# Products of an eight-core DLRM tower: one factor read from PSUM, low parts on GpSimd, x through a DRAM scratch

### Which function is being tuned?

```python
def _cin(x, Ws, bs):            # x: B, F=32, D=32
    h = x
    for i, (W, b) in enumerate(zip(Ws, bs)):     # O = 128, 128, 1
        z = jnp.einsum('bhd,bmd,ohm->bod', h, x, W.reshape(O, H, F))
        z = jax.nn.relu(z + b[None, :, None])
        h, direct = (z[:, :half, :], z[:, half:, :])   # last layer: direct = z
        directs.append(direct)
    return jnp.sum(jnp.concatenate(directs, axis=1), axis=-1)
...
h = jnp.concatenate([z, dense_ctx], axis=1)
h = jnp.maximum(h @ W_top1 + b_top1, 0.0)
h = jnp.maximum(h @ W_top2 + b_top2, 0.0)
y = h @ W_top3
```

### What does the change do?

- Of every product one factor is read from PSUM. hrep and the broadcast x (written into pz0 before layer 0 accumulates there) are copied to PSUM by ScalarE from the SBUF tiles that the DMA fills.
- VectorE makes all ten products of a step, some of them two slots at once (128 x 2048). The slots' fate stands in HOW: "p" is a product put into PSUM with its low part by VectorE, "g" a product in SBUF with its low part by GpSimd, "v" one in SBUF with its low part by VectorE, "w" one used whole. GpSimd makes no products.
- Two slots of ten are whole in steps 1 to 8, five in step 0, one in steps 9 to 14.
- x is written twice to a DRAM scratch x2, and each set of rotations is read from there in one DMA of 128 x 2048.
- The rest of x-x is done in two matmuls instead of three; pz0 and pV have one buffer each instead of two.
- 32 gathers are issued first (29 before), then 4 in each of steps 1 to 8.

```diff
...
-STREAM = [("L0", 0, 0), ("L1", 0, 0), ("L0", 1, 0), ("L1", 0, 1), ("L1", 1, 0), ("L1", 1, 1), ("L1", 2, 0), ("L1", 2, 1),
-          ("L1", 3, 0), ("L1", 3, 1)]
-MAKERS = ["vWvgvWvgvW"] * 10 + ["vWvgvgvggW"] * 5 + ["vgvgvWvW"]
...
-P_RING, PG_RING, PART_RING = 2, 4, 6
-XQ_RING = 3
-FIRST_GATHERS = 29
-STEP_GATHERS = [3, 4, 3, 4, 4, 4, 3, 3, 3, 4] + [0] * (NQ - 10)
...
+STREAM = [("L0", 0, 0), ("L0", 1, 0)] + [("L1", 2 * late + j, half) for late in range(2) for half in range(2)
+                                         for j in range(2)]
+HOW = {-1: "pv", 0: "pvwwpwwvpw", **{q: "pggwpggwpg" for q in range(1, 9)},
+       **{q: "pgggpggwgg" for q in range(9, 15)}, 15: "--gggggwpv"}
+PAIR_RING, PART_RING = 4, 6
+DIRECT_RING = 3
+HEAD_GATHERS = QUAD * GATHERS
+FIRST_GATHERS = 2 * HEAD_GATHERS
+STEP_GATHERS = [0] + [GATHERS] * 8 + [0] * (NQ - 9)
...
+        x2 = nc.dram_tensor("x2", (NQ, 2, F, T), F32, kind="Internal").ap()
...
+        XE, XL = sb("XE", [128, 2, 4, T]), sb("XL", [128, 2, 4, T])
...
+        P = sb("P", [128, PAIR_RING, 4, T])
         Phi, Plo = sb("Phi", [128, PART_RING, 2, T], F32R), sb("Plo", [128, PART_RING, 2, T], F32R)
-        PX = sb("PX", [128, T])
-        PXhi, PXlo = sb("PXhi", [128, 2, T], F32R), sb("PXlo", [128, 2, T], F32R)
-        direct = sb("direct", [128, 2, T])
+        PXhi, PXc = sb("PXhi", [128, T], F32R), sb("PXc", [128, 2, T], F32R)
...
-        pz0, pz1, pV = ps("pz0", [128, 2, T]), ps("pz1", [128, 2, T]), ps("pV", [128, 2, T])
-        pM = ps("pM", [128, 2, T])
...
+        pz0, pz1, pV = ps("pz0", [128, T]), ps("pz1", [128, 2, T]), ps("pV", [128, T])
+        hrep, pP = ps("hrep", [128, 2, T]), ps("pP", [128, 2, T])
...
+        def rotations_of(x):
+            tile, loaded = (XE, early_loaded) if x.u < 2 else (XL, late_loaded)
+            first = 2 * (x.u % 2)
+            return tile[:, x.q % 2, first:first + 2, :], loaded[x.q % 2], 16 * (x.q // 2 + 1)
+        def products_at(x):
+            if x.how == "p":
+                return pP[:, :, :]
+            first = 2 * (x.at % 2)
+            return P[:, x.pair % PAIR_RING, first:first + 2, :]
...
+            def write_head(c):
+                sp.wait_ge(xg_gathered[c], 16 * GATHERS)
+                for copy in range(2):
+                    to = bass.AP(tensor=x2.tensor, offset=(2 * c + copy) * F * T, ap=[[128, 128], [1, 128]])
+                    sp.dma_start(to, XG[:, c, :]).then_inc(x2_head[c], 16)
...
+            def load_early(q):
+                written(q)
...
+                of = bass.AP(tensor=x2.tensor, offset=2 * q * F * T, ap=[[T, F], [SHIFT_S * T, REP], [1, 4 * T]])
+                sp.dma_start(XE[:, q % 2, :, :], of).then_inc(early_loaded[q % 2], 16)
...
+                of = bass.AP(tensor=x2.tensor, offset=2 * q * F * T, ap=[[T, F], [0, REP], [1, T]])
+                sp.dma_start(xrepS[:, :], of).then_inc(xrep_loaded, 16)
...
-                nc.gpsimd.tensor_tensor(Pg[:, ring % PG_RING, :, :], pair,
-                                        hrep[:, x.q % 2, x.half, :].unsqueeze(1).broadcast_to([128, 2, T]),
-                                        ALU.mult).then_inc(made_g, 1)
...
+            def low_part(x):
+                pool.wait_ge(hi_ready, x.part)
+                r = (x.part - 1) % PART_RING
+                nc.gpsimd.tensor_tensor(Plo[:, r, :, :], products_at(x), Phi[:, r, :, :].bitcast(F32),
+                                        ALU.subtract).then_inc(low_g, 1)
...
+            def factors(x):
+                if x.kind == "L1":
+                    dve.wait_ge(hrep_ready, 2 * x.q + x.half + 1)
+                    other = hrep[:, x.half, :]
+                else:
+                    dve.wait_ge(xrep_ready, x.q + 1)
+                    other = pz0[:, :]
+                rotated, loaded, value = rotations_of(x)
+                dve.wait_ge(loaded, value)
+                return rotated, other
             def product(x):
-                ring = x.made - 1
-                if ring >= P_RING:
-                    dve.wait_ge(lo_ready, BY_MAKER["v"][ring - P_RING].part)
-                pair, loaded, value = xrot_pair(x.q, x.u)
-                dve.wait_ge(loaded, value)
-                if x.kind == "L1":
-                    dve.wait_ge(h_loaded[x.q % 2], 32 * (x.q // 2 + 1))
-                    other = hrep[:, x.q % 2, x.half, :]
+                if x.how == "p" and x.psum_free:
+                    dve.wait_ge(low_v, x.psum_free)
+                rotated, other = factors(x)
+                nc.vector.tensor_tensor(products_at(x), rotated, other.unsqueeze(1).broadcast_to([128, 2, T]),
+                                        ALU.mult).then_inc(made, 1)
+            def wide_product(x):
+                _, other = factors(x)
+                tile = XE if x.u < 2 else XL
+                nc.vector.tensor_tensor(P[:, x.pair % PAIR_RING, :, :], tile[:, x.q % 2, :, :],
+                                        other.unsqueeze(1).broadcast_to([128, 4, T]), ALU.mult).then_inc(made, 1)
+            def low_part(x):
+                dve.wait_ge(hi_ready, x.part)
+                r = (x.part - 1) % PART_RING
+                nc.vector.tensor_tensor(Plo[:, r, :, :], products_at(x), Phi[:, r, :, :].bitcast(F32),
+                                        ALU.subtract).then_inc(low_v, 1)
...
-                nc.vector.tensor_tensor(P[:, ring % P_RING, :, :], pair,
-                                        other.unsqueeze(1).broadcast_to([128, 2, T]), ALU.mult).then_inc(made_v, 1)
...
+                nc.vector.tensor_tensor(pP[rows, 0, :], XQ[rows, k, :], XQrot[rows, :], ALU.mult).then_inc(px_made, 1)
...
+                nc.vector.scalar_tensor_tensor(PXc[rows, r, :], pP[rows, 0, :], low_t[rows, :],
+                                               PXhi[rows, :].bitcast(F32), ALU.mult, ALU.subtract).then_inc(low_v, 1)
...
+            def spread_x(q):
+                if q >= 1:
+                    act.wait_ge(z0_read, q)
+                act.wait_ge(xrep_loaded, 16 * (q + 1))
+                nc.scalar.copy(pz0[:, :], xrepS[:, :]).then_inc(xrep_ready, 1)
+            def spread_h(q, half):
+                if q >= 1:
+                    act.wait_ge(made, slot_of(q - 1, "L1", 7 + 2 * half).made)
+                act.wait_ge(h_loaded[half], 16 * (q + 1))
+                nc.scalar.copy(hrep[:, half, :], hrepS[:, half, :]).then_inc(hrep_ready, 1)
...
-                nc.tensor.matmul(acc, W0xlo[rows, n, :], PXhi[rows, r, :], start=False, stop=False)
-                nc.tensor.matmul(acc, W0xhi[rows, n, :], PXhi[rows, r, :], start=False, stop=False)
-                nc.tensor.matmul(acc, W0xhi[rows, n, :], PXlo[rows, r, :], start=False, stop=True).then_inc(z0_done, 1)
...
+                nc.tensor.matmul(pz0[:, :], W0x[rows, c, 0, :], PXc[rows, k % 2, :], start=False, stop=False)
+                nc.tensor.matmul(pz0[:, :], W0x[rows, c, 1, :], PXc[rows, k % 2, :], start=False,
+                                 stop=True).then_inc(z0_done, 1)
...
```

More of the change, by code:

```diff
@@ L78, with __init__ @@
 class Slot:
[L81 to L84, removed]
+    def __init__(self, entry, how, step, at):
+        self.kind, self.u, self.half = entry
+        self.how, self.step, self.at = how, step, at
         self.q = step + 1 if self.kind == "L0" else step
[L88 to L101, removed]
@@ L126, in px_unit @@
[L126 to L141, removed]
+        self.split = how != "w"
+STEPS = {q: [Slot(STREAM[at], how, q, at) for at, how in enumerate(HOW[q]) if how != "-"] for q in range(-1, NQ)}
@@ new lines, with vector_lows @@
+SLOTS = [x for q in range(-1, NQ) for x in STEPS[q]]
+PARTS = [x for x in SLOTS if x.split]
+PAIRS = [SLOTS[n:n + 2] for n in range(0, len(SLOTS), 2)]
+STEP_PAIRS = {q: [p for p in PAIRS if p[0].step == q] for q in range(-1, NQ)}
+WHOLE = sorted({8 * x.half + 2 * x.u + t for x in SLOTS if x.kind == "L1" and not x.split for t in range(2)})
+assert all(x.at % 2 == 0 for x in SLOTS if x.how == "p") and STEPS[NQ - 1][-1].split
+def vector_lows(n):
+    before = [x for x in PAIRS[n - 1] if x.how == "v"] if n > 1 else []
+    return before + [x for x in PAIRS[n] if x.how == "p" or (n == 0 and x.how == "v")]
@@ new lines, in tensor_lows @@
+def tensor_lows(q, at):
+    step = {x.at: x for x in STEPS[q]}
+    back = {x.at: x for x in STEPS.get(q - 1, [])}
+    if q == -1:
+        behind = [step[0], step[1]] if at == 1 else []
+    elif at < 2:
+        behind = [back[8 + at]] if 8 in back else []
+    elif at == 2:
+        behind = [step[0], step[1]] if 0 in step else [back[8], back[9]]
+    elif at == 3:
+        behind = []
+    else:
+        behind = [step[at - 2]]
+    if q == NQ - 1 and at == 9:
+        behind += [step[8], step[9]]
+    return [x for x in behind if x.split]
@@ new lines, in count @@
+def count():
+    for n, x in enumerate(PARTS):
+        x.part = n + 1
+    for n, x in enumerate([x for x in SLOTS if x.how == "g"]):
+        x.low = n + 1
+    made = low_v = psum_free = 0
+    px_low = {}
```

(208 more changed lines are left out.)

550 lines of the change are left out of this document (207 added, 343 removed).

### What does the profiler show before the change?

How to read it: one execution, slowest core, us unless ns; L and a number is a source line. 1 busy time by engine, 2 the same in 40 slices (tenths; PEclk the granted TensorE clock), 3 DMA queues, 4 the chain that set the end, 5 groups by cost and what they waited for, 6 DMA issues and landing times.

```text
span 520.2 us, 3734 instructions; the slowest of 8 cores (503.1 to 520.2 us)
## 1 busy us (share of the span) xinstructions
PE 360.5 (69%) x1100; PEld 227.9 (44%) x1100; DVE 429.2 (83%) x270; ACT 195.3 (38%) x252; POOL 353.5 (68%) x152
## 2 busy tenths in 40 slices
PE   0660638696777769796867788678476886976990
PEld 0540335353544445453544455355344554553660
DVE  1343399996959999999999999999999999699510
ACT  1321325243534344434443444345424352544220
POOL 4885646949497979497979497849877665647000
PEclk9975569887697979887987879789779879798966
DMA  7572666676566576468575568656564655050000
GB/s 208 112 170 63 144 140 140 146 152 139 116 143 138 140 157 141 103 149 166 142 152 131 110 130 167 147 110 135 117 140 83 147 117 120 0 105 17 0 0 0
DMA packets 37655, 61.61 MB, mean 118 GB/s; under 512 B 7058, under 2 KB 9380, under 8 KB 37508
## 3 DMA queue, kind: packets, MB, share of 16 engines
q1 hardware_dynamic: 34068, 57.75, 51.8%
q10 hardware_dynamic: 1520, 2.59, 1.8%
q0 software_dynamic: 2048, 1.05, 1.2%
HBM read 4.84 MB, written 0.00 MB: 9 GB/s over the span
## 4 chain that ended last, share of the span: by engine, by line
DVE 49%; issue 24%; PE 7%; DMA 6%; ACT 4%; another core or an unknown queue 3%; SPq 3%; POOL 1%; DVEq 0%; ACTq 0%; POOLq 0%
DVE Plo L474 24%; DVE P L463 18%; DVE h L513 3%; SPq L326 2%; DMA xrot_late<-XW 2%; ACT Phi L611 2%; PE pz L753 1%; DVE PX L492 1%; PE pz L758 1%; DVE feat L520 1%; DMA XG<-in_table,ids_t 1%; DMA hrep<-hT_rows 1%; POOL Pg L430 1%; DMA XQ<-XD 1%
## 5 line engine op out<-in xcount | busy, mean ns | idle before, releaser
L430 POOL TENSOR_TENSOR Pg<-xrot_early,hrep 128x1024 f32<-128x1024 f32 x47 | 153.8, 3286 | 87.5 <-DMA hrep<-hT_rows 67.2
L611 ACT CAST Phi<-P 128x1024 fp32r<-128x1024 f32 x76 | 79.6, 1049 | 190.1 <-DVE P L463 176.2
L474 DVE TENSOR_TENSOR Plo<-P,Phi 128x1024 fp32r<-128x1024 f32 x76 | 142.2, 1873 | 10.2 <-ACT Phi L611 10.2
L430 POOL TENSOR_TENSOR Pg<-xrot_late,hrep 128x1024 f32<-128x1024 f32 x37 | 103.2, 2793 | 19.2 <-PE pz L758 11.5
L753 PE MATMUL pz<-Plo,W1hi 128*128 128x512 f32 x172 | 64.6, 460 | 71.4 <-DVE Plo L474 71.4
L758 PE MATMUL pz<-Pg,W1f 128*128 128x512 f32 x168 | 107.6, 776 | 7.3 <-POOL Pg L430 7.3
L474 DVE TENSOR_TENSOR Plo<-Pg,Phi 128x1024 fp32r<-128x1024 f32 x42 | 88.8, 2114 | 11.5 <-ACT Phi L611 11.4
L420 POOL DMA_INDIRECT XQ<-in_table,ids_t x48 | 78.1, 1627 | 8.8 <-issue 6.3
L749 PE MATMUL pz<-Phi,W1lo 128*128 128x512 f32 x172 | 80.0, 465 | 0.0
L753 PEld LDWEIGHTS pz<-Plo,W1hi 128*128 128x128 f32 x172 | 33.5, 213 | 91.5 <-DVE Plo L474 86.2
L750 PE MATMUL pz<-Phi,W1hi 128*128 128x512 f32 x172 | 72.0, 419 | 0.0
(11 more groups left out here) (78 smaller groups left out, 306.5 us busy)
## 6 DMA issues: line engine op xcount, KB each, us to landing
xrot_early<-XW SPq DMA_DIRECT2D x64, 256.0 KB
xrot_late<-XW SPq DMA_DIRECT2D x64, 256.0 KB, 5.2
hrep<-hT_rows SPq DMA_DIRECT2D x32, 256.0 KB, 4.2
XW<-XD SPq DMA_DIRECT2D x64, 104.0 KB
xrep<-XD SPq DMA_DIRECT2D x16, 256.0 KB
XD<-XQ SPq DMA_DIRECT2D x24, 64.0 KB, 2.7
Pg<-in_w ACTq DMA_DIRECT2D x1, 1024.0 KB, 7.8
XQrot<-XW SPq DMA_DIRECT2D x4, 256.0 KB
```

The costliest lines, as they stand in the source:

```text
L430: nc.gpsimd.tensor_tensor(Pg[:, ring % PG_RING, :, :], pair, hrep[:, x.q % 2, x.half, :].unsqueeze(1).broadcast_to([128, 2, T]), ALU.mult) ...
L474: nc.vector.tensor_tensor(Plo[:, r, :, :], whole, Phi[:, r, :, :].bitcast(F32), ALU.subtract).then_inc(lo_ready, 1)
L611: nc.scalar.copy(Phi[:, (x.part - 1) % PART_RING, :, :], whole).then_inc(hi_ready, 1)
```

### What were the times without the change?

| | us |
|---|---|
| median of 3 runs | 518.29 (517.21 to 518.68) |
| span of the profiled execution (slowest core, core 1) | 520.2 |
| spans of the 8 cores | 503.1 to 520.2 |
| VectorE busy | 429.2 (83%) |
| TensorE matmul busy | 360.5 (69%) |
| GpSimd busy | 353.5 (68%) |
| ScalarE busy | 195.3 (38%) |
| DMA traffic | 61.61 MB, mean 118 GB/s |
| chain that ended last | DVE 49%, issue 24%, PE 7%, DMA 6%, ACT 4% |

### What happened to the run time?

Faster: a run takes 15.5% less time than it did.

The changed kernel takes 438.56 us (433.53 to 441.14) against 518.21 us: a ratio of 0.8448, interval 0.8389 to 0.8507. Times are medians over all executions, and ratios leave out those more than 1.5% above the fastest of their kernel. It is 79.7 us faster, inside the range of 400 to 458 us and 13 us above the 426 us forecast.

What follows compares the result with a forecast made beforehand. TensorE and GpSimd were to take over from VectorE as the bound, at 21.5 us a step against 27.2. Fifteen steps give 85 us and larger transfers 7: 518 - 92 = 426 us, between 400 and 458.

Steps and rivals of the forecast that it cites:

- a factor in PSUM frees VectorE: All products and the "p" slots' low parts: with one factor in PSUM, VectorE's exclusion by GpSimd was expected to go.
- 17 us of work a step: VectorE per step: ten products and three low parts, 13 times 1.21, and about 1.4 of small ones: 17 us.
- The case that it named for a slower end: PSUM factor not freeing VectorE from GpSimd: 29.5 us in steps 1 to 8, about 579 us; slower given 0.05.
- GpSimd's term: GpSimd per step: five low parts at 2.49 and four gathers at 1.79, 19.6 us (steps 1-8); 17.4 (9-14).
- TensorE's term: TensorE per step: nearly the same number of matmuls, so 20.6 us as before, with some slack.
- 21.5 us a step: Middle of the kernel: three engines near 17 to 21 us, with waits between them, 21.5 instead of 27.2.
- the 85 forecast: Middle of the kernel: fifteen steps give back 15 x 5.7 = 85 us.
- the 7 us that it took off besides for the larger transfers: Larger transfers were to save some 7 us more, beyond the gain of the steps.
- The start: Start of the kernel: little change, since the DRAM scratch costs a round trip but saves copies.

### Why was the prediction right, and which terms were mis-sized?

**The main cause.** The kernel went from 518.2 to 438.6 us because VectorE, which now reads one factor of its products from PSUM, and GpSimd no longer hold each other up. While GpSimd works on data in SBUF, a VectorE operation with both inputs in SBUF is held until GpSimd's ends: in the kernel before, 1.21 us became 3.4 beside one GpSimd product and 5.92 across two. A VectorE operation with one input in PSUM is not held. With the products' factors put back in SBUF and nothing else changed, the kernel took 497.3 us, its 128x1024 products of h with the early rotations going back from 1.22 us to 2.5 and 2.7 and GpSimd's low parts (product less its high part) from 2.39 to 3.28; with VectorE's low parts reading SBUF as well it took 520.4 us, so that nothing of the gain was left. The Trainium skill ("SBUF — State Buffer", "Who interferes with whom") says that a DVE instruction with at most one SBUF input does not contend with GpSimd outside the two-port modes, and one with two SBUF inputs contends with a GpSimd instruction that reads SBUF; these traces agree, with 2.27 to 2.29 us for each of 39 double-width products with a factor in PSUM, and a mean of 3.2 us for the 17 of XE with spread h once that factor lies in SBUF.

**What was read rightly.** The prediction took it that a factor in PSUM frees VectorE from a single small product of the kernel before that read PSUM: it ran in 0.68 us in the midst of a pair of GpSimd's products. It put VectorE at 17 us of work a step; it measured 16.7. The case that it named for a slower end, that a PSUM factor would not free VectorE, did not come: no product with such a factor is stretched. Its price for that case, 29.5 us a step and 579 us, from VectorE's and GpSimd's work simply added up, was too high as well: with all operands back in SBUF a step took 27.5 us and the kernel 520.4.

**GpSimd's term was too long.** It was put at 19.6 us in steps 1 to 8, with gathers at 1.79 us, the duration that they had beside VectorE's SBUF operations. Over steps of both kinds it measured 15.6 us, with gathers at a mean of 1.00 us; the forecast's own sum with that is 5 x 2.39 + 4 x 1.00 = 16.0. The gathers were stretched by the same thing as the products: their mean is 1.46 us with the factors back in SBUF and 1.95 with the low parts too.

**TensorE's term was a busy time of other matmuls, at another clock.** 20.6 us a step was taken as nearly fixed, since the number of matmuls hardly changes (1100 and 1098). It measured 18.0 us. The mix changed: fewer products are used whole, in float32 matmuls, and more are split. The float32 ones before and after, from the two pages:

```profile
L758 PE MATMUL pz<-Pg,W1f 128*128 128x512 f32 x168 | 107.6, 776 | 7.3 <-POOL Pg L430 7.3
...
L751 PE MATMUL pz<-P,W1f 128*128 128x512 f32 x112 | 58.2, 646 | 0.7 <-issue 0.7
```

They lost 49 busy us, and the three groups of split matmuls of h, up from 172 to 200 each, gained 31 (216.6 to 247.3). The clock goes with it too: with the same matmuls, 18.0 us at a granted clock of 0.88 became 16.8 us (272.79 of 320 us, at 19.7 us a step) at 0.96 once the load of XE, the next rotations, was issued ahead of h. These are means over stretches at 2.4 and at 1.2 GHz; before, it was 0.85. The 20.6 us were no floor.

**What failed: 21.5 us a step, with the new loads counted as a gain.** For each of the kernel's steps of 16 samples the forecast took the longest engine's work, 19.6 to 20.6 us, and a little for waits. The step measured 22.9 us though no engine had more than 18.0 us to do in it. Fifteen steps so gave back 65 us on the slowest core, not the 85 forecast (no wait for a load is in its sum), and the 7 us that it took off besides for the larger transfers had the wrong sign, as a transfer is what made the steps wait. SyncE issued the 1 MB load of the next rotations (XE) behind the spreading of h over the partitions, and so only once h was there; the load landed 8.5 us later, VectorE waited 64.5 us for it in all, and the next h hung on the products made from it. A loop through h, SyncE's order, that load and back to h set the step. With three quarters of the load left out the kernel took 395.6 us; with the whole load, issued ahead of h, it took 402.4 us (ratio 0.7831 of the kernel before, 0.7758 to 0.7905), at 19.7 us a step. So the bytes do no harm once the order is right, and the late order does little harm with a quarter of the bytes. 19.7 us lies between the prediction's 19.6 for GpSimd and 20.6 for TensorE, but not for its reason: in that kernel TensorE is busy 16.8 us a step, VectorE 16.2 and GpSimd 14.8. In a stretch of 45 us of it some 58% of the chain of waits are VectorE's instructions, 19% ScalarE's and 23% issue; what sets the 19.7 us was not tested.

**The start.** The forecast left it nearly as it was. On the slowest cores the first h came 15.1 us earlier (34.9 against 50.0), which by luck covered most of the 20 us that the steps lacked: 15.1 + 65.1 + 2.6 behind the last h is the 82.8 us between the spans. But in the kernel before five of eight cores had their first h at 37.3 to 38.4 us and three at 48.1 to 50.0, and the run with the factors in SBUF had it at 51.6 us on its slowest core and at 34.3 to 35.1 us on the other seven. On a core with its first h at 37.9 us before and 38.5 after, the start gave nothing and the steps 78 us (27.3 to 22.1 each). What holds some cores up at the start was not settled, and cannot be put down to the change.

**What the parts are worth.** The low parts read from PSUM bring 23 us when the factors lie in SBUF (520.4 against 497.3), and nothing that shows when they do not: with them back in SBUF, and all products double-width, the changed kernel took 432.0 us (ratio 0.8392, 0.8328 to 0.8456). The 22 us that they stretched went into time in which VectorE had stood waiting for ScalarE's high parts (33.7 us before its low parts became 5.5); its wait for XE hardly changed (64.5 and 61.7 us). With the XE load issued ahead of h the factors in PSUM are worth 77 us (479.4 against 402.4) instead of 59 (497.3 against 438.6). The runs at 497.3, 520.4, 479.4 and 395.6 us are single executions, where the four of the changed kernel spread over 8 us and the four with the early load over 10, so differences under that are not shown.

### What carries over to other kernels?

Where VectorE looks full beside a busy GpSimd, look at single operations in the timeline: durations that jump from their shortest to about that plus GpSimd's operation (1.21 to 3.4 us beside one of 2.4 here) point to mutual exclusion, and a copy of a broadcast operand into PSUM by an engine with time to spare takes it away. Once the bound engine is freed, what was issued late can become the chain, as the XE load did here: walk the in-order queue of each engine, and issue loads that depend on nothing new ahead of those that wait. Terms of engine time taken from a contended trace, and from one granted clock, can be too long for a kernel without the contention, as GpSimd's 19.6 us for 16.0 was.

### What did the runs show of the hardware?

- The indirect gathers that GpSimd issues, and not only its arithmetic, are held up by VectorE operations with both inputs in SBUF. Their means are 1.00 us in the changed kernel, 1.20 with VectorE's low parts in SBUF, 1.46 with the products' factors in SBUF and 1.95 with both; in the kernel before, one gather took 7.53 us while VectorE ran seven such operations back to back.
- TensorE's granted clock, a mean over stretches at 2.4 and at 1.2 GHz, was 0.85 before (70 to 480 us, TensorE busy 76% of them), 0.88 after (79%) and 0.96 with the XE load issued ahead of h (85%; both 60 to 380 us). With the products' factors in SBUF it was 0.89 at 73% busy, so the busy share alone does not order them, and what set it was not tested.
- Reading a factor from PSUM costs VectorE nothing in itself: 1.21 to 1.23 us for 128x1024, as for the shortest with both in SBUF (1.21).
